# An attention and expert layer: the start and the two-pass loop in one block, with the maxima handed over by matmul and copy

## The diff under test

- One block instead of two; the tiles that only the start needs share memory with tiles that the loop needs later.
- The maxima go by four matmuls of two columns against the identity straight to partitions 96 and 97 of a PSUM bank, and by one ScalarE copy into `qs`. No DMA. For this the second operand has 2 extra rows instead of 4; the last head has no special path.
- Lags of 6, 8 and 10 steps instead of 8, 10 and 12.
- Two expert units ahead of the loop, and then three in eight steps, with shorter lags; four buffers of first-layer weights instead of eight, with the split into high and rest spread over the loop; w1 loaded in part within the loop.
- Four bias buffers instead of five.
- Queries are taken from the key tokens in reverse (`ps[:, 1, ::-1]`): 8 tiles of tokens instead of 12 in the start. Tokens are laid out by the host so that a partition's data are contiguous; the own tokens for the residual are loaded at step 3.
- The standard deviation by GpSimd's power of -0.5 instead of ScalarE's square root and VectorE's reciprocal.
- DMAs in another order: bias parameters, mask and the first head's key rows from ScalarE's queue; the store of `k_parts` and `q_parts` ahead of the wait for the router; biases and rows of the next heads before the routing weights.
- The join of the two maxima is a `tensor_reduce` instead of a `tensor_tensor`; the stationary value operand of `weigh` has 9 columns instead of 32.
- Where all experts are done, GpSimd adds one tile in each step; before, two in every fourth step and one in the others.

```diff
-    T_LAG, E_LAG, PV_LAG, MAX_AT = 8, 10, 12, 5
+    T_LAG, E_LAG, PV_LAG, MAX_AT = 6, 8, 10, 5
-    FILL = [0, 1, 2, 3, 4, 6, 7]
-    FIRST = [(-1, 0, 0, 0, 0, 1, 3)] + [(k, 0, 0, 0, 0, 1, 3) for k in FILL]
-    LATER = [(T_LAG + 2 + QT * i, 1, 1, 1, 2, 3, 6) for i in range(UNITS - len(FIRST))]
-    SPLIT_AT = [None, None, 0, 0, 0, 0, 4, 5]
+    FIRST = [(-1, -1, -1, -1, -1, 4, 7), (-1, -1, -1, -1, -1, 5, 8)]
+    LATER = [(8 * (i // 3) + (3, 6, 9)[i % 3], 1, 1, 1, 2, 3, 5) for i in range(UNITS - len(FIRST))]
+    HIGH_AT = [None, None, 0, 4, 10, 14, 20, 26]
+    SPLIT_AT = [None, None, 1, 5, 11, 15, 21, 27]
...
-                def load_max(h):
-                    sp.wait_ge(s_mc, h + 1)
                     if h >= ROWS:
                         sp.wait_ge(s_t, 2 * QT * (h - ROWS + 1))
-                    sp.dma_start(qs[KM:P, h % ROWS, :].rearrange("n (t q) -> n t q", q=P),
-                                 mT[:, h % 2, :]).then_inc(s_mr[h % ROWS], 16)
...
 def turn_max(h, k):
-                    nc.tensor.matmul(ps[rows, B_MAX, 0:P], m2[:, :, :].rearrange("p n t -> p (n t)"), ident_b[:, :],
-                                     start=True, stop=True, tile_position=at).then_inc(s_mt, 1)
+                    for t in range(QT):
+                        mm = nc.tensor.matmul(ps[MROW:BROWS, B_MAX, t * P:(t + 1) * P], m2[:, :, t], ident_b[:, :],
+                                              start=True, stop=True, tile_position=(0, MROW))
+                    mm.then_inc(s_mt, 1)
...
 def copy_max(h):
-                        nc.scalar.copy(mT[:, h % 2, :], ps[0:MPART * QT, B_MAX, 0:P]).then_inc(s_mc, 1)
+                    nc.scalar.copy(qs[MROW:BROWS, h % ROWS, :], ps[MROW:BROWS, B_MAX, :]).then_inc(s_mc, 1)
...
 SyncE, before the loop
-                sp.wait_ge(s_cc, 1)
-                sp.dma_start(comb_dram, comb_rows[:, :]).then_inc(s_cst, 16)
-                sp.dma_start(q_parts.rearrange("h n d t -> n h d t")[2], part(0, 2)).then_inc(s_pst, 16)
-                sp.dma_start(k_parts.rearrange("h d n t -> (h d) n t"), parts_k[:, :, :]).then_inc(s_pst, 16)
-                sp.wait_ge(s_cst, 16)
-                load_comb(sp, 0)
-                sp.wait_ge(s_pst, 16 * (NPART + 1))
-                load_rows(sp, 1)
-                load_bias(sp, 1)
-                load_comb(sp, 1)
-                load_rows(sp, 2)
-                load_comb(sp, 2)
+                load_bias(0)
+                sp.wait_ge(s_p3, G)
+                sp.dma_start(k_parts.rearrange("h d n t -> (h d) n t"), parts_k[:, :, :]).then_inc(s_pst, 16)
+                for m in range(NPART):
+                    store_q(m)
+                load_bias(1)
+                sp.wait_ge(s_pst, 16 * (NPART + 1))
+                load_rows(1)
+                sp.wait_ge(s_cc, 1)
+                sp.dma_start(comb_dram, comb_rows[:, :]).then_inc(s_cst, 16)
+                load_bias(2)
+                load_rows(2)
+                sp.wait_ge(s_cst, 16)
+                load_comb(0)
+                load_rows(3)
+                load_bias(3)
+                load_rows(4)
+                load_comb(1)
+                load_w1(2)
...
 def join_max(h):
-                    nc.vector.tensor_tensor(negmax[:, h % 2, :], negmax2[:, h % 2, 0, :], negmax2[:, h % 2, 1, :],
-                                            ALU.min).then_inc(s_mn, 1)
+                    nc.vector.tensor_reduce(negmax[:, h % 2, :], negmax2[:, h % 2, :, :], AX.X,
+                                            ALU.min).then_inc(s_mn, 1)
```

More of the change, by code:

```diff
@@ new lines, in fused_layer @@
+    GATE_AT, UP_AT, TANH_AT, SILU_AT, TIMES_AT, WEIGHT_AT, DOWN_AT = zip(
+        *FIRST, *((k, *(k + lag for lag in lags)) for k, *lags in LATER))
+    HIGH_AT = [None, None, 0, 4, 10, 14, 20, 26]
+    SPLIT_AT = [None, None, 1, 5, 11, 15, 21, 27]
+    DRAIN_AT = STEPS
+    LATE_MAX = 1
+    WEIGH_SOONER = STEPS + 5
+    RESIDUAL_AT = STEPS + 7
+    FILLERS = 4
+    SPLIT = MPART
+    LAST = STEPS + OUT_AT
+    HG = 4
+    TURN_AT = [max(DOWN_AT[-1] + 1 + h, h * QT + OUT_AT + 2) for h in range(H)]
@@ new lines, in fused_layer, with adder @@
+    B_TURN = (B_UP, B_FFN, B_UP, B_FFN)
+    B_RES, B_ATTN = B_MAX, (B_OUT, 0)
+    B_VALUE, B_SIGM = (2, 1), (B_MAX, 3)
+    def adder(i):
+        k, n = divmod(i, 2)
+        if k + T_LAG >= DRAIN_AT:
+            return V
+        return (PATTERN if k + T_LAG < DOWN_AT[-1] else PATTERN_END)[k % QT][n]
+    adders = [adder(i) for i in range(2 * STEPS)]
+    moved = [adders[:i + 1].count(G_) for i in range(2 * STEPS)]
+    by_vector = [adders[:i + 1].count(V) for i in range(2 * STEPS)]
+    FOUR = STEPS - T_LAG + 1
@@ new lines, in key_bank, with before, is_step, tiles_of @@
+    def key_bank(k):
+        return 0 if k >= FOUR and (k - FOUR) % 2 == 0 else 2
+    def before(k):
+        return k - 1 if k < FOUR else k - 2
+    def is_step(k):
+        return 0 <= k < STEPS
+    def tiles_of(k, who):
+        return [i for i in (2 * k, 2 * k + 1) if adders[i] == who] if is_step(k) else []
+    def head_at(k, at):
+        h, r = divmod(k - at, QT)
+        return h if r == 0 and 0 <= h < H else None
+    def drain_weighs(k):
+        first = last = k - PV_LAG
+        if k >= WEIGH_SOONER:
+            last += 1
+        if k > WEIGH_SOONER:
+            first += 1
+        return [i for i in range(first, last + 1) if is_step(i)] if k >= STEPS else []
@@ L56, in fused_layer, with units, gates, turns @@
+    def units(at, k):
+        return [u for u in range(UNITS) if at[u] == k]
+    def gates(k):
+        return sum(at < k for at in GATE_AT)
+    def turns(k):
+        return sum(h * QT + MAX_AT <= k for h in range(H))
+    def out_bank(h):
+        return B_OUT if h < H - 1 else B_UP
+    def rows_count(h):
+        first = 2 * NPART if h % ROWS == 0 else 0
+        return 32 * (h // ROWS) + (16 * first if first else 32)
     with ExitStack() as ctx:
@@ L133, in fused_layer @@
+        pT = sb("pT", [P, PT_BUF, 2, 512])
+        spare = pT[0:HC, :, :, :].rearrange("p b n c -> p (b n c)")
+        bump = [spare[:, c * REL:(c + 1) * REL] for c in range(NC)]
+        rel = spare[:, NC * REL:(NC + 1) * REL]
+        z = sb("z", [P, Z_BUF, 2, 512])
+        xT, xTq = z[:, 0, :, :], z[:, 1, 0, :]
         s_x = [sem(f"x_loaded{g}") for g in range(G)]
@@ L158, in fused_layer @@
         s_pj = sem("projected")
-        s_p1 = [sem(f"part1_done{j}") for j in range(G)]
+        s_p1 = [sem(f"part1_done{j}") for j in range(3)]
         s_r1 = sem("rest1_done")
@@ new lines, in fused_layer, with part @@
+        s_rs = sem("residual_summed")
+        s_rc = sem("sums_inverted")
+        s_an = sem("attn_normalised")
+        s_at = sem("attn_transposed")
+        s_atc = [sem(f"attnT_copied{n}") for n in range(2)]
+        s_gt = sem("gate_projected")
+        s_si = sem("sigmoid_done")
+        s_ml = sem("gated_done")
+        s_fi = sem("result_done")
+        s_out = sem("result_stored")
+        def part(j, n):
+            return parts_q[:, n, :] if j == 0 else parts_k[:, n, (j - 1) * 512:j * 512]
@@ new lines, in _ @@
+                for k in range(LAST):
+                    if 1 <= k <= 2:
+                        load_comb(k + 1)
+                    if k == 3:
+                        sp.dma_start(x_own[:, :, :], x_q).then_inc(s_own, 16)
+                        load_comb(4)
+                    if k == 7:
+                        load_w1(3)
+                        for e in range(5, E):
+                            load_comb(e)
+                        sp.dma_start(wg[:, :], w_gate).then_inc(s_late, 16)
+                        for n in range(2):
+                            sp.dma_start(bg[:, :, n, :],
+                                         b_gate.rearrange("(a p d) -> a p d", a=1, p=2)).then_inc(s_late, 16)
+                    h = head_at(k, T_LAG + QT)
+                    if h is not None and h + ROWS < H:
+                        load_rows(h + ROWS)
+                    if h is not None and h + BIAS_BUF < H:
+                        load_bias(h + BIAS_BUF)
@@ new lines, in _ @@
+                pool.wait_ge(s_z, ROWS)
+                pool.wait_ge(s_wl, 1)
+                nc.gpsimd.memset(ks[MROW:BROWS, :, :], 1.0).then_inc(s_one, 1)
+                pool.wait_ge(s_one, 1)
+                w1_rest(1)
+                for k in range(LAST):
+                    if (h := head_at(k, QT)) is not None:
+                        split_max(h)
+                    for i in tiles_of(k - T_LAG, G_):
+                        add(i)
+                    for e in (e for e in range(E) if SPLIT_AT[e] == k):
+                        w1_rest(e)
+                    for u in units(WEIGHT_AT, k):
+                        weight(u)
@@ new lines, in times_up, with add_max @@
+                def times_up(u):
+                    dve.wait_ge(s_gs, u + 1)
+                    dve.wait_ge(s_u, u + 1)
+                    if u >= YU_BUF:
+                        dve.wait_ge(s_wt, u - YU_BUF + 1)
```

(59 more changed lines are left out.)

971 lines of the change are left out of this document (398 added, 573 removed).

## The program it belongs to

```python
xn = layernorm(x)                      # x: (4, 1024, 128)
k, v, q = split(xn @ w_in, 3)          # 16 heads of 8
scores = q @ k.T / sqrt(8) + bias[h, key - query]     # sum of 21 bumps per head
attn = softmax(scores) @ v
a, g = split(attn @ w_gate + b_gate, 2)
probs = softmax(xn @ router_w.T)       # 8 experts, the best 2 are kept
combine = one_hot(topk(probs, 2)) * weights
h = xn @ w1[e]                         # 128 -> 2 x 256
y = silu(h[:256]) * h[256:]
ffn = sum over e of combine[e] * (y @ w2[e])
out = x + a * sigmoid(g) + ffn
```

## The kernel as it stood

| what | value |
|---|---|
| measured, median of 3 | 206.7 us (205.37 to 219.15) |
| profiled execution, span of the slowest core | 203.5 us (cores 200.2 to 203.5) |
| TensorE busy | 172.6 us (85%) |
| VectorE busy | 168.6 us (83%) |
| ScalarE busy | 135.7 us (67%) |
| GpSimd busy | 140.7 us (69%) |
| chain that ended last | TensorE 47%, DMA 14%, VectorE 12% |
| in it, DMA `qs<-mT` | 6% |
| in it, DMA `comb_all<-comb_rows` | 5% |
| in it, DMA `k_parts<-parts_k` | 3% |

### Profiler output for the unedited kernel

How to read it: one execution, slowest core, us unless ns; L and a number is a source line. 1 busy time by engine, 2 the same in 40 slices (tenths; PEclk the granted TensorE clock), 3 DMA queues, 4 the chain that set the end, 5 groups by cost and what they waited for, 6 DMA issues and landing times.

```text
span 203.5 us, 4615 instructions; the slowest of 8 cores (200.2 to 203.5 us)
## 1 busy us (share of the span) xinstructions
PE 172.6 (85%) x1573; PEld 87.9 (43%) x1573; DVE 168.6 (83%) x451; ACT 135.7 (67%) x213; POOL 140.7 (69%) x148
## 2 busy tenths in 40 slices
PE   4389958794943979999999999999999879779993
PEld 4353844461520434454444544444444324324562
DVE  5788886864860799999999999999899999999913
ACT  5794542410111486898888988889899797798921
POOL 8903957225840978899999999999898878882000
PEclk9958995899995799999999999999999999999999
DMA  4996249589996033415153251541523500000001
GB/s 113 183 328 236 56 100 282 70 189 245 242 208 208 14 95 95 133 55 180 30 166 120 69 180 31 166 138 58 183 87 108 175 9 4 0 4 0 3 0 53
DMA packets 10493, 23.48 MB, mean 115 GB/s; under 512 B 1496, under 2 KB 5372, under 8 KB 10342
## 3 DMA queue, kind: packets, MB, share of 16 engines
q1 hardware_dynamic: 10470, 23.19, 40.7%
HBM read 21.26 MB, written 1.65 MB: 113 GB/s over the span
## 4 chain that ended last, share of the span: by engine, by line
PE 47%; DMA 14%; DVE 12%; POOL 4%; issue 3%; SPq 2%; ACT 2%; POOLq 0%; DVEq 0%; ACTq 0%
PE ps L890 12%; PE ps L875 12%; PE ps L853 9%; DVE biased_s L1000 6%; DMA qs<-mT 6%; DMA comb_all<-comb_rows 5%; PE ps L272 4%; POOL z L820 3%; DMA k_parts<-parts_k 3%; DVE negmax L1008 2%; DVE z L1018 2%; PE ps L222 2%; PE ps L223 2%; PE ps L221 2%; PE ps L903 1%
## 5 line engine op out<-in xcount | busy, mean ns | idle before, releaser
L820 POOL TENSOR_TENSOR z<-st,bias 128x512 f32<-128x512 f32 x70 | 88.8, 1281 | 16.7 <-ACT st L1089 16.3
L1000 DVE CUSTOM_DVE_ANT_0 biased_s<-ps,bias 128x512 f32<-128x512 f32 x128 | 82.7, 685 | 17.9 <-PE ps L853 15.2
L1096 ACT ACTIVATE pT<-z 128x1024 f32<-128x1024 f32 x64 | 67.3, 1060 | 0.4 <-DVE z L1018 0.2
L1089 ACT COPY st<-ps 128x512 f32<-128x512 f32 x70 | 39.4, 584 | 25.1 <-PE ps L875 24.6
L853 PE MATMUL ps<-ks,qs 126*128 126x512 bf16 x128 | 42.5, 393 | 6.2 <-DVE negmax L1000 5.6
L875 PE MATMUL ps<-qs,ks 128*128 128x512 bf16 (+1 forms) x128 | 39.6, 391 | 6.9 <-DMA qs<-mT 6.2
L890 PE MATMUL ps<-pT,vu 128*32 128x128 f32 x1024 | 41.0, 278 | 0.0
L1018 DVE TENSOR_TENSOR z<-ps,bias 128x512 f32<-128x512 f32 x58 | 38.7, 686 | 1.2 <-PE ps L875 1.2
L890 PEld LDWEIGHTS ps<-pT,vu 128*32 128x32 f32 x1024 | 24.2, 109 | 16.5 <-issue 13.7
L264 POOL TENSOR_TENSOR y<-yu,comb_all 128x512 f32<-128x512 f32 x16 | 20.4, 1278 | 13.6 <-DMA comb_all<-comb_rows 13.0
L853 PEld LDWEIGHTS ps<-ks,qs 126*128 126x128 bf16 x128 | 11.5, 100 | 35.8 <-DVE negmax L1000 23.1
(11 more groups left out here) (121 smaller groups left out, 164.5 us busy)
## 6 DMA issues: line engine op xcount, KB each, us to landing
bias<-bias_rel SPq DMA_DIRECT2D x16, 704.0 KB, 5.5
ks<-k_parts SPq DMA_DIRECT2D x15, 144.0 KB
bias<-w1T SPq DMA_DIRECT2D x4, 512.0 KB, 10.0
comb_all<-comb_rows SPq DMA_DIRECT2D x8, 256.0 KB, 11.3
qs<-q_parts SPq DMA_DIRECT2D x15, 72.0 KB
w2s<-w2T SPq DMA_DIRECT2D x1, 1024.0 KB, 9.6
k_parts<-parts_k SPq DMA_DIRECT2D x1, 768.0 KB, 6.0
x_keys<-x_k SPq DMA_DIRECT2D x2, 256.0 KB, 5.4
```

What stands on the lines that cost most here:

```text
L820: nc.gpsimd.tensor_tensor(z[:, k % Z_BUF, n, :], st[:, at % ST_BUF, :], bias[:, (k // QT) % BIAS_BUF, off:off + Q], ALU.add).then_inc(s_ga, 1)
L1000: nc.vector.tensor_tensor_reduce(biased_s[:, n, :], ps[:, n, :], bias[:, h % BIAS_BUF, off:off + 512], -1.0, HIGHEST, ALU.add, ALU.min, ne ...
L1089: nc.scalar.copy(st[:, at % ST_BUF, :], ps[:, key_bank(i // 2) + i % 2, :]).then_inc(s_mvd, 1)
L1096: nc.scalar.activation(pT[:, k % PT_BUF, :, :], z[:, k % Z_BUF, :, :], ACT.Exp).then_inc(s_e, 1)
```

## Expected

The kernel was taken as bound first by transfers, then by TensorE. Gains of 13.5 (first nine steps), 3 (start), 3.1 (drain) and 1 us, less 9 for moved units, gave 11.6 us, so 195 us, range 188 to 204.

## Measured

Change in run time: +4.5%.

The changed kernel takes 214.3 us (median of 4 runs, 213.51 to 215.80) against 206.0 us for the kernel before in the same job: 1.045 times the time, 95% interval 1.038 to 1.052. It is slower by 4.5%. The ratio leaves out executions in the slower state, in which some cores run at a lower granted clock, such as one of 219.15 us of the kernel before, and so is not the quotient of the two medians.

The account below looks back on a forecast made before the run.

Parts of the forecast that it names:

- Nine steps in 20 us, 13.5 us gained: First pass, first to tenth step: without the maxima's transfer, 18.6 us of TensorE work, 20 with waits, instead of 33.6.
- the named transfer: Start: the first head's maxima into the second operand, landing 12.95 us after issue, named as cause of the stall.
- A unit moved out of the stall costs 2.26 us, 9 us for four: After the tenth step's start: twelve expert units follow instead of eight, giving back 4 x 2.26 = 9 us.
- The engines wait for each other: Stage with three units in eight steps: 0.4 us more per step, 14 us over 35, 209 us; chance of slower 0.06.
- The start: Before the loop: one token group less to normalise and key rows from a second queue, estimated at 3 us gained.
- The drain: End of the kernel: lags shorter by two steps, 2 x 1.56 = 3.1 us gained.
- steps 44 to 63: The part without expert units: left unchanged save about 1 us gained.

## Review

### Why the prediction was wrong

The prediction was 195 us, from 188 to 204, with a chance of 0.06 for slower. The kernel takes 214.3 us, 4.5% more than the 206.0 us of the kernel before.

**The main cause.** In steps 10 to 44 of the 64, TensorE, ScalarE and GpSimd wait for each other once per head around the handover of the maxima, on top of the expert work that was moved there. That stretch takes 88.2 us instead of 72.5, and all other stretches together are 7.6 us shorter. Of the 15.7 us, 9.2 are moved work: 23 first-layer and 13 second-layer products instead of 16 and 8, at 0.70 and 0.86 us. Nearly all the rest is the handover. With it left out of the changed kernel (no split on GpSimd, no small matmuls, no copy on ScalarE, no waits on them) the stretch takes 82.3 us and the kernel 205.2, level with the kernel before (ratio 0.999, 0.996 to 1.002).

The handover's own work is hardly what costs: with the old lags of 8, 10 and 12 steps and the whole handover in place, the stretch takes 82.0 us, as much as without it. Its place costs. The first pass sets when the maxima are ready. The shorter lag of 6 steps pulled GpSimd's double addition (2.54 us) to right ahead of the split of the maxima, together with the weighting of an expert unit (1.28 us) and in some heads a split of expert weights (1.26 us), and left one step between the turning of the maxima and the scores that need them. In one head the split started at 83.68 us, 4 us after its input was there, and TensorE stood until 84.19 us. With only the double addition moved behind the split the stretch took 85.0 us and the kernel 211.5. The old lags shorten the stretch more without curing the kernel (213.0 us), since the drain then takes 25 to 29 us instead of 19.9. Putting the small matmuls behind ready work on TensorE won nothing (215.5 us), as ScalarE then stood for them.

The Trainium skill, page "TensorE: Matmul & The Clock Gate", section "Part 3: Packing small matmuls — row/col tiling", says that matmuls start and end strictly in program order. The trace agrees for the wait: the weighing matmuls, whose inputs were ready, start at 84.20 us, right behind the first small matmul, which waited until 84.19. It doesn't agree for every start: the four small matmuls stand ahead of all the weighing ones in the program, yet three weighing matmuls start at 84.20 us, ahead of two small ones at 84.25 and the last at 84.36. The kernel places the small ones at column 96 of the array and the weighing ones at columns 0, 32, 64 and 96. The measurement decides: the first small matmul held the ready work back, and the later three did not hold all of it.

**"Nine steps in 20 us, 13.5 us gained": this step failed.** They took 29.9 us instead of 33.6, 3.7 us gained. I took the named transfer, 12.95 us for the maxima, for the cause, and it was only the last in a full queue. With it gone, two others ended the same stalls: the store of the query parts, 8.40 us to land, and the second expert's routing weights, 10.63 us. With the routing weights stored and loaded ahead of later heads' biases and rows, and not a byte less, the nine steps took 21.9 us and the kernel 209.1. So 20 us was near what a queue in a better order gives; that this change had one was never read from a row. Of the 19 us between forecast and result, this step is 9.8. The Trainium skill, page "DMA: Bandwidth & Descriptors", section "Queues, rings and completion order", says that each of the DMA engines takes the descriptors of a queue in the order of its ring; that a new order of the same transfers wins 5.2 us agrees with it.

**"A unit moved out of the stall costs 2.26 us, 9 us for four": right for TensorE's work, and not the whole price of the stage.** The moved work is 9.2 us, but the stretch grew by 15.7; the sum had no term for waits there. In the kernel before, four units left out of its first steps changed nothing (204.8 us in both), so they were free there, as I said. In the changed kernel four units left out of steps 9 to 37 won 2.3 us in all and not 9, as the waits around the maxima then set the pace. With the units spread evenly, two to eight steps, eight steps took 19.7 us where the kernel before took 17.0, and the whole kernel 218.0 us: the density of the units wasn't the cause.

**"The engines wait for each other": named as the other side, with its chance too low.** The prediction gave this side 14 us over TensorE's work and a time of 209 us. The stretch measured 88.2 us against 80.3 us of work, 7.9 us more, and the stall at the start was added to it; so the size of the wait was put too high and the time still too low. I blamed density and ScalarE's copy, and density was wrong. The missing look was at phase: from the lag, the list of GpSimd's additions and the fixed step of the maxima, one can write down what stands ahead of the split, before any run.

**Small terms.** The start came 0.5 us earlier and not 3. The drain is 2.5 us shorter (3.1 forecast), and steps 44 to 63 are 0.9 us shorter (1 forecast).

**What stays open.** About 3 us of the handover's 6 us came back with GpSimd's order and the rest only with the longer lags; which of the things that a lag changes gives that rest wasn't tried alone. With the handover left out, steps 10 to 44 take 82.3 us against 80.3 us of counted work, and the kernel before 72.5 against 71.1, so little else is hidden there. No run had both the better queue order and the better order on GpSimd, so whether the two gains add up wasn't tried. Of the other parts of the change (one block, the reversed queries, the standard deviation on GpSimd, the join of the maxima, the narrower value operand) none was tested by itself.

### What to carry to other kernels

- In a loop where each engine runs its program in order, a lag is a phase as well as a distance. When it changes, write down for every engine what now stands ahead of the short instruction that another engine waits for, and put long, patient work behind it.
- A transfer that ends a stall in a full queue can be merely the last one in it. Before taking its wait as the gain, ask which transfer would land next and who needs it.
- Work that fills a stall is free. Moving it is only worth something once the stall is gone, and the new place can cost more than the work's own length, as other engines' work moves with it.

### What the runs showed that I had not expected

- A copy of the maxima to 2 partitions x 512 elements on ScalarE takes 577 ns (16 instances, 577 to 578), while the former one of 8 partitions x 128 elements takes 250 ns (15 instances, 250 to 256): fewer partitions, and dearer. In these rows the time goes with the elements per partition and not with the partitions: 588 ns for 128 partitions x 512 elements, 265 ns for 128 x 128.
- TensorE's granted clock was 0.50 from 36 to 50 us in the kernel after, and 0.91 and 1.00 from 36 to 45 and from 45 to 50 us in the kernel before. TensorE was busy for 3.97 of 9 us (36 to 45) instead of 7.67. In the kernel before with four units left out of its first steps the granted clock of those 9 us was 0.50 to 0.67 by core, and with all units 0.76 to 1.00: the units that filled the stall also went with the higher clock, though the time of that kernel didn't change without them. A first-layer matmul at 44.19 us took 0.63 us, the same one at 25.97 us 0.40.
